# Sorted feed-forward: the first products of a block quad in two column halves of TensorE

## The edit

The first weights lose their 65th column. Of the four blocks of a quad, the first and third products go to output partitions 0 to 63, the second and fourth to partitions 64 to 127, that is to the two column halves of TensorE. ScalarE reads either half of the partitions and writes the hidden rows to partitions 0 to 63 as before; the bias is kept in the leaf's row for both halves. The row of ones in the hidden tile is written once by GpSimd, in its loop over the first attention's batches, and TensorE waits for it before the first second product.

```diff
--- before.py
+++ after.py
@@ -1122,7 +1122,7 @@
         w_loaded, x_loaded = early.w_loaded, early.x_loaded
         zeroed, pre_ready, x_used = sem("zeroed"), sem("pre_ready"), sem("x_used")
         xn_ready, sq_ready, split_ready = sem("xn_ready"), sem("sq_ready"), sem("split_ready")
-        high_ready = sem("high_ready")
+        high_ready, ones_ready = sem("high_ready"), sem("ones_ready")
         xscale_ready, yscale_ready = sem("xscale_ready"), sem("yscale_ready")
         pv_done, y_ready, qn_ready = sem("pv_done"), sem("y_ready"), sem("qn_ready")
         sel_ready, carry_ready, max_ready = sem("sel_ready"), sem("carry_ready"), sem("max_ready")
@@ -1254,6 +1254,10 @@
             sent = 0
             for b in range(NB):
                 pool.wait_ge(qn_ready, HC * (b + 1))
+                if b == PER + 1:
+                    pool.wait_ge(split_ready, 2 * NC * b)
+                    pool.memset(H[LW:LW + 1, :, :], 1.0).then_inc(ones_ready, 1)
+                    pool.wait_ge(ones_ready, 1)
                 for c in range(NC):
                     split(b, c)
                     if b > PER + 1:
@@ -1330,8 +1334,9 @@
                     q = st[1]
                     ps = full(act, st)
                     for m in range(4):
-                        ins = act.activation(H[0:LW + 1, q % 2, m * P:(m + 1) * P], ps[0:LW + 1, m * P:(m + 1) * P], ACT.Relu,
-                                             bias=WB[0:LW + 1, q % NBUF, m, LW + 1 + D:LW + 2 + D])
+                        half = slice(m % 2 * LW, m % 2 * LW + LW)
+                        ins = act.activation(H[0:LW, q % 2, m * P:(m + 1) * P], ps[half, m * P:(m + 1) * P], ACT.Relu,
+                                             bias=WB[half, q % NBUF, m, LW + 1 + D:LW + 2 + D])
                     freed(st, ins)
                 elif kind == "fo":
                     q = st[1]
@@ -1833,10 +1838,12 @@
                     evacuated(pe, ("fx", q))
                     ps = take(st)
                     for m in range(4):
-                        ins = pe.matmul(ps[0:LW + 1, m * P:(m + 1) * P], WB[:, q % NBUF, m, 0:LW + 1], XT[:, q % 2, m * P:(m + 1) * P], start=True, stop=True)
+                        ins = pe.matmul(ps[m % 2 * LW:m % 2 * LW + LW, m * P:(m + 1) * P], WB[:, q % NBUF, m, 0:LW], XT[:, q % 2, m * P:(m + 1) * P], start=True, stop=True)
                     fill(st, ins)
                 elif kind == "fo":
                     q = st[1]
+                    if q == 0:
+                        pe.wait_ge(ones_ready, 1)
                     evacuated(pe, ("fh", q))
                     ps = take(st)
                     for m in range(4):
@@ -1900,7 +1907,7 @@
     rows[:, 0:lw, lw + 1:lw + 1 + d] = w2
     rows[:, lw, lw + 1:lw + 1 + d] = b2
     rows[:, 0:lw, lw + 1 + d] = b1
-    rows[:, lw, lw + 1 + d] = 1.0
+    rows[:, lw:2 * lw, lw + 1 + d] = b1
     return rows.reshape(nl * d, -1)
```

## What the kernel has to compute

```python
for _ in range(DEPTH):
    pw = node_w[cur]
    score = jnp.einsum('nd,nd->n', xf, pw) + node_b[cur]
    cur = 2 * cur + 1 + (score >= 0).astype(jnp.int32)
leaf = cur - N_NODES
sel = jax.nn.one_hot(leaf, N_LEAVES, dtype=xf.dtype)
hidden_all = jax.nn.relu(jnp.einsum('nd,ldh->lnh', xf, w1) + b1[:, None, :])   # h = 64
hidden = hidden_all * sel.T[:, :, None]
out = jnp.einsum('lnh,lho->no', hidden, w2) + sel @ b2
```

## Where the time went without the edit

| | us |
|---|---|
| median of three runs | 2539.01 |
| the profiled execution | 2541.36 |
| its span | 2539.6 |
| TensorE busy in the span | 2275.7 (90%) |
| VectorE busy | 1809.6 (71%) |
| ScalarE busy | 1306.8 (51%) |
| GpSimd busy | 502.4 (20%) |

### Profiler output for the unedited kernel

One profiled execution on the slowest core, in us unless ns is written; L12 is line 12 of the kernel. 1 busy time (PEld: TensorE's weight loads), 2 busy tenths in 40 slices (PEclk: granted clock), 3 DMA queues, 4 the chain that ended last, 5 costly groups with the idle time before them and its releaser, 6 DMA issues. The chain is left out here.

```text
span 2539.6 us, 67400 instructions
## 1 busy us (share of the span) xinstructions
PE 2275.7 (90%) x25220; PEld 1758.0 (69%) x25220; DVE 1809.6 (71%) x6019; ACT 1306.8 (51%) x2642; POOL 502.4 (20%) x694
## 2 busy tenths in 40 slices
PE   6999999999999999999976888998889978798998
PEld 5877777777787777778764555554557666687776
DVE  6677877777877778787766677778775447454677
ACT  4454555445544555445523566665566643454443
POOL 1000000000000000000001111011367127774451
PEclk9999999999999999999988899999899999899999
DMA  3000000000000000000100000000036561777311
GB/s 103 25 29 2 29 29 29 2 29 29 29 24 7 29 29 29 2 29 29 40 6 1 5 9 10 10 1 10 23 106 191 159 184 57 212 217 211 91 53 28
DMA packets 167564, 135.85 MB, mean 53 GB/s; under 512 B 18752, under 2 KB 156608, under 8 KB 165696
## 3 DMA queue, kind: packets, MB, share of 16 engines
q1 hardware_dynamic: 150928, 104.88, 14.3%
q0 software_dynamic: 12288, 25.19, 3.3%
q10 hardware_dynamic: 4016, 1.38, 0.2%
HBM read 91.54 MB, written 58.72 MB: 59 GB/s over the span
## 5 line engine op out<-in xcount | busy, mean ns | idle before, releaser
L1586 DVE TENSOR_REDUCE b_MX<-bank 128x1 f32<-128x512 f32 (+3 forms) x304 | 194.4, 655 | 76.1 <-PE bank L1729 42.8
L1325 ACT ACTIVATE b_PTb<-bank,b_scal 128x512 f32<-128x512 f32 x288 | 185.8, 689 | 91.9 <-PE bank L1757 50.1
L355 ACT ACTIVATE tmp<-bank 128x512 f32<-128x512 f32 x256 | 161.0, 650 | 126.1 <-PE bank L742 126.0
L380 ACT ACTIVATE region<-bank 128x512 f32<-128x512 f32 x128 | 77.3, 604 | 247.5 <-PE bank L807 247.5
L1228 POOL DMA_INDIRECT sorted_in<-region,b_POS x192 | 185.6, 967 | 57.7 <-issue 56.8
L317 POOL TENSOR_TENSOR hlo<-hT,hhi 128x512 fp32r<-128x512 f32 x16 | 20.4, 1275 | 814.6 <-ACTq L346 814.6
L1356 ACT ACTIVATE b_Pb<-bank,b_nb 128x512 f32<-128x512 f32 x128 | 86.9, 683 | 175.5 <-DVE b_nb L1648 173.4
L605 DVE TENSOR_TENSOR PT<-bank,mask 128x512 f32<-128x512 f32 x256 | 163.8, 681 | 17.7 <-PE bank L769 17.7
L769 PE MATMUL bank<-QT,region 64*128 64x128 f32 x2048 | 149.4, 285 | 1.3 <-DVE PT L605 1.3
L1333 ACT ACTIVATE region<-bank,region 65x128 f32<-65x128 f32 x288 | 81.3, 360 | 132.2 <-PE bank L1836 132.2
L769 PEld LDWEIGHTS bank<-QT,region 64*128 64x128 f32 x2048 | 124.8, 188 | 33.7 <-issue 28.5
(11 more groups left out here) (254 smaller groups left out, 5835.6 us busy)
## 6 DMA issues: line engine op xcount, KB each, us to landing
region<-c_leaves SPq DMA_DIRECT2D x288, 97.0 KB
sorted_in<-c_zero SPq DMA_DIRECT2D x96, 192.0 KB, 3.3
region<-sorted_in SPq DMA_DIRECT2D x72, 256.0 KB, 3.8
sorted_out<-region SPq DMA_DIRECT2D x72, 256.0 KB
xl<-L_attn_x SPq DMA_DIRECT2D x16, 256.0 KB, 3.2
x_mid<-region SPq DMA_DIRECT2D x16, 256.0 KB, 2.8
b_X<-x_mid SPq DMA_DIRECT2D x8, 512.0 KB, 3.6
out<-b_O SPq DMA_DIRECT2D x16, 256.0 KB, 2.6
```

The costliest lines, as they stand in the source:

```text
L355: act.activation(tmp[:, n % NE, :], ps[:, :], ACT.Exp).then_inc(exp_ready, 1)
L1325: freed(st, act.activation(PTb[:, n % NPT, :], full(act, st)[:, :], ACT.Exp, scale=scal[:, 2:3]))
L1586: freed(st, dve.tensor_reduce(mine[:, part, h:h + heads], ps, AX.X, ALU.max))
```

## Timing with the edit

The edit hardly moved the run time (+0.23%).

The kernel takes 2545.48 us with the change (median of 17 executions, 2539.33 to 2549.94) against 2539.4 us before (17 executions, 2534.48 to 2545.54). The ratio is 1.0023, with a 95% interval of 1.0015 to 1.0031. The profiled execution is the second shortest of the changed kernel, 2540.12 us with a span of 2538.3 us and a mean granted clock of 0.961. The six executions of 2548 us and more had 0.956 or 0.957, and the profiled execution before, 2541.36 us, was at 0.967. So the 6 us do not show as a whole between these two traces; what they show is what each stage won and lost.

A forecast was written before the change was run, and what follows sets the result against it. It took TensorE as the limit in the first and last stretches, transfers and GpSimd's queue between. Savings of 9.6 + 2 + 3.4 = 15 us gave 2525 us, between 2517 and 2534.

The forecast's parts named there:

- last tree of the first half: 2030 to 2082 us: leaf and block transfers end most waits; 12 quads, perhaps half on the chain, give 2 us.
- last tree of the second half: 2318 to 2364 us: last 11 quads with TensorE full, 11 x 0.40 = 4.4 us; leaf transfers may take back 1.
- strongest way to the other side: After 2030 us: lower clock costs some 25 us, less 13 gained, about 2551 us; slower given chance 0.03.
- the price of a set: First products of each quad: two tiles instead of four, 0.87 to about 0.45 to 0.5 us, 0.40 saved.
- The attention products that served as the model: 32-column weights: sixteen 256-column streams take 1.00 us, 62 ns each, taken as showing that such tiles overlap.
- Where TensorE is the limit: 1886 to 2030 us: TensorE 93% busy, 24 quads at 0.40 us each save 9.6 us.
- GpSimd's queue of gathers and scatters: 2082 to about 2305 us: issues back to back, TensorE waits 34.0 us for sorted blocks; 25 quads gain nothing.
- The row of ones set once: Row of ones on GpSimd: claimed off the path, no time in the sum.
- ScalarE was passed over as off the path: ScalarE's narrower eviction of the first products: claimed off the path, no time in the sum.

## Looking back

### Why the prediction was wrong

The forecast was 2525 us, faster by 15; the kernel became 6 us slower, 2545.48 against 2539.4 us.

**The main cause is TensorE's clock in the trees that transfers feed.** In the last tree of the first half the clock granted from 2040 to 2060 us was 0.91 before and 0.57 after, where 0.50 is 1.2 GHz and 1.00 is 2.4 GHz. In both traces it falls in the first waits for sorted blocks (1.4 and 2.8 to 2.9 us), is full again 4 to 5 us after them, and falls a second time: before, at 2056 us, after waits of 1.34 and 1.60 us, for 3 us; with the change, at 2042 us, after waits of 0.66 and 1.20 us and two sets of 0.59 us instead of 0.87 (a set is the first products of one quad, eight records), for 17 us. At 1.2 GHz a quad takes 3.91 us without a gap, against 2.11 at the full clock, so TensorE sets the pace of a tree that the loading of blocks and leaves paced before: the three steps of a quad (transposes, first products, second products) hold 51% of the chain of waits from 2030 to 2083 us with the change, 19% before. In the trace of a kernel with the halves in the last 48 quads only, the low stretch lasted 51 us, this tree took 60.1 us instead of 51.9, and the last tree of the second half 64.5 instead of 62.4; that kernel was as slow as the whole change (2544.81 us, ratio 1.0021), while with the halves in the first 24 quads only the loss was gone (ratio 1.0000). More work brought the clock back: with the first products of that one tree issued twice it was 1.00 from 2040 to 2060 us, and the kernel took 2540.8 us (ratio 1.0004, 0.9993 to 1.0016, which just touches the 1.0015 to 1.0031 of the change).

The trace of the change is of one of its shortest executions, and in it this tree is only 1.3 us longer. That the other executions lose by the clock too is seen in its mean over all of them: 0.959 with the change and 0.960 with the halves in the last 48 quads, against 0.968 before and 0.967 with the halves in the first 24.

The prediction had named this as its strongest way to the other side, at about 2551 us, and had left it a chance of 0.03. The mechanism was right and the chance far too low. It had priced a whole tree at the lower clock at 25 us; With the halves in the last 48 quads only, 51 us at that clock made the tree 8.2 us longer, not 25: before, TensorE stood idle for 12.6 of 52 us in it, and there it was busy for 49.2 of 50.

**The step that failed first was the price of a set, "from 0.87 to about 0.45 to 0.5 us, so 0.40 us saved".** The second was the clock, left out of the sum. The set fell to 0.59 us, and the transposes before it and the second products behind it each grew by 0.10 us, because their first weights are no longer loaded ahead. The net is 0.09 us for a quad, less than a quarter of what was forecast. The overlap was judged rightly: with the same 64-column weights all in one half a set takes 1.02 us, 0.43 more than side by side, and where a set was issued twice the second one added 0.43 us. What was put at nothing is the price of a 64-column set among full-width ones, about 0.35 us: 0.10 before it, 0.15 at its own two ends, 0.10 behind it. It takes most of the 0.44 us that the overlap saves. Between its ends the set keeps the old pace, record for record: in one half the records start 0.109 us apart, as the 65-column ones do. The attention products that served as the model run sixteen to a group, so the same ends would weigh half as much there; no run separates them.

**The stretches were read rightly, the sizes not.** Where TensorE is the limit, 24 quads should have given 9.6 us; they gave 2.6 (143.6 to 141.0 us), close to 24 x 0.09 = 2.2. The last tree of the first half should have given 2 us, and lost 1.3 to 8.2 in the three traces with each set issued once, side by side. The last tree of the second half should have given 3.4 us, and lost 0.9 to 5.9 in the four traces with products side by side there. Two figures were misread without harm to the sum: from 1886 to 2030 us TensorE is busy for 138.38 of 144 us, 96% and not 93%, and of its 34.0 us of waits for sorted blocks 22.5 lie between 2082 and 2305 us, the rest in the trees before and after.

**What held.** GpSimd's queue of gathers and scatters took 222.3 to 223.3 us in all eight traces, whatever TensorE did, so the 25 quads beside it were indeed worth nothing. The row of ones set once costs nothing that shows: alone with the 64-row Relu it gave 2539.34 us against 2540.03 (ratio 1.0002, 0.9991 to 1.0012). ScalarE was passed over as off the path, but its 288 Relus fill 104.7 us instead of 81.3. In an order that brought them to 88.7 us the kernel still took 2544.43 us (ratio 1.0015), with the clock at 0.58 from 2040 to 2060 us, so this isn't the main cause.

**What stays open.** Why the clock stays down: with the halves in the last 48 quads, TensorE was busy for 20.00 of 20 us from 2060 to 2080 us at 0.50 throughout. The Trainium skill, "TensorE: Matmul & The Clock Gate", Part 1, says that the throttled clock is the default and that activity releases it; in this trace the release did not come in those 20.00 us, though records filled them. In the last tree of the first half the clock fell in all eight traces. It was low for at most 7 us at a time with full-width sets (0.88 us), with sets all in one half (1.02 us) and with two overlapped sets in a row, and for as long as 17, 51 and 48 us with single overlapped sets of 0.59 us. The waits differ between these traces too, so what in the sets keeps the clock down isn't shown.

### What to carry to other kernels

Before packing products side by side, price the change of tile width on both sides of the group: with groups of eight 128-column float32 records it ate about 0.35 of the 0.44 us that the overlap saved, so put groups of the same width next to each other or make them longer (a second set in a row cost 0.43 us here, the first 0.59). Where TensorE waits on transfers, shortening its work can gain nothing and cost the full clock, as here; read the granted clock of that stretch, and give a lower clock there a real chance. Divide the span at the points where one queue hands over to the next, and compare stage by stage: here that separated 2.6 us won from 1 to 8 us lost in executions that differ by several microseconds as a whole.

### What the runs showed of the hardware that was not expected

- A set of eight float32 records with 64-column weights, streaming 128 columns, pays about 0.35 us for standing between full-width groups. All in one column half it takes 1.02 us against 0.88 with 65 columns, plus 0.10 us on either side, though the records inside start 0.109 us apart in both. Side by side a first set takes 0.59 us and a second one right behind it 0.43.
- Relus that read products and bias from partitions 0 to 63 and 64 to 127 in turn don't overlap, 0.363 us each; read from the same partitions they follow at 0.282 us, and in pairs at 88.7 / 288 = 0.308 us.
- TensorE stayed at 1.2 GHz for some 50 us while its records filled 49.2 of 50 us, and a kernel with 12 more sets of first products came out faster than the one without them, 2.7 against 6.1 us above the kernel before, with intervals that just touch.
